# Second layer's experts add their weighted rows onto the stored output with scatters, in place of a stage that gathers them

### What is the reference?

```python
def _moe_forward(x, Wr, br, W1, b1, W2, b2):
    routing = softmax(x @ Wr.T + br)
    sel_w, sel_idx = top_k(routing, 2)
    sel_w = sel_w / sum(sel_w, axis=-1, keepdims=True)
    combine = zeros((N, E)).at[arange(N)[:, None], sel_idx].add(sel_w)
    h = gelu(einsum('nd,edf->enf', x, W1) + b1[:, None, :])
    y = einsum('enf,efd->end', h, W2) + b2[:, None, :]
    return einsum('ne,end->nd', combine, y)
...
x = x + _moe_forward(layernorm(x), ...)
```

### What does the change do?

`combine1` and `slot_out` are gone. `finish_layer1` stores x to the output beside the normalised rows, which now lie in `routed_rows`, 512 features and eight gate weights a row; `route1` computes and stores the weights, a row number for each slot (empty slots get spare rows of the output behind row N), and for each tile how many scatters must have landed before its own: all those of earlier experts. In `experts1` VectorE copies the gates out of the gathered rows and picks the tile's, ScalarE multiplies y by it, and GpSimd scatters y with addition onto the output. SyncE turns the landing of the scatters into the count that GpSimd and VectorE wait for. GpSimd issues the gathers for two rounds on, when x has been copied out of PSUM, ahead of a round's scatters.

```diff
@@ finish_layer1
-                    sp.dma_start(k.hn_rows.rearrange("(i j p) d -> i p j d", j=TB, p=P)[n], xn[:, :, :]).then_inc(xn_stored, 16)
-                sp.wait_ge(zero_stored, 16)
+                    sp.dma_start(blocks(k.routed_rows[:, 0:D])[n], xn[:, :, :]).then_inc(xn_stored, 16)
+                    sp.dma_start(blocks(k.out[0:NPAD])[n], k.x[:, n * TB:(n + 1) * TB, :]).then_inc(x_stored, 16)
                 sp.wait_ge(xn_stored, 16 * NB)
+                sp.wait_ge(x_stored, 16 * NB)
...
@@ route1
+                v.tensor_tensor(tmp[:, :, :], oh[:, 0], bcast_last(k.weights[:, :, 0], E1), ALU.mult)
+                chain(v.tensor_tensor(combine[:, :, :], oh[:, 1], bcast_last(k.weights[:, :, 1], E1), ALU.mult))
+                v.tensor_tensor(combine[:, :, :], combine[:, :, :], tmp[:, :, :], ALU.add).then_inc(combine_ready, 1)
...
+                v.memset(begins[:, 0, 0:1], 0.0)
+                chain(v.tensor_tensor(begins[:, 0, 1:], te[0:1, 1:], te[0:1, 0:MT - 1], ALU.not_equal))
+                chain(v.tensor_tensor(begins[:, 0, :], begins[:, 0, :], k.iota[0:1, 0:MT], ALU.mult))
+                chain(v.tensor_tensor_scan(begins[:, 1, :], begins[:, 0, :], begins[:, 0, :], 0.0, ALU.max, ALU.max))
+                v.tensor_scalar(k.scatter_after[:, :], begins[:, 1, :], float(TB), None, ALU.add)
...
+                v.tensor_tensor(k.slot_rows[:, :], lane_f[:, :], empty[:, :], ALU.add)
...
+                act.wait_ge(combine_ready, 1)
+                act.dma_start(k.routed_rows[:, D:].rearrange("(t p) e -> p t e", p=P), combine[:, :, :]).then_inc(combine_stored, 16)
+                act.wait_ge(combine_stored, 16)
...
@@ experts1
             def _(sp):
-                rows = k.slot_out[0:MT * P].rearrange("(t p) d -> t p d", p=P)
-                sp.sem_inc(y_free, TB)
+                sp.sem_inc(landed, TB)
                 with sp.Fori(0, R) as i:
                     for j in range(TB):
-                        sp.wait_ge(y_done, i * TB + (j + 1 + TB))
-                        sp.dma_start(rows[i * TB + j], y[:, j, :]).then_inc(y_stored, 16)
-                    sp.wait_ge(y_stored, i * (16 * TB) + 16 * TB)
-                    sp.sem_inc(y_free, TB)
+                        sp.wait_ge(added[j], i * 16 + 16)
+                        sp.sem_inc(landed, 1)
 
             @block.gpsimd
             def _(pool):
-                for n in range(MT):
-                    if n >= TB:
-                        pool.wait_ge(turned, n + 1)
-                    pool.indirect_dma_start(xin[:, n % TB, :], None, k.hn_rows[:, :],
+                def gather(n):
+                    pool.indirect_dma_start(xin[:, n % TB, :], None, k.routed_rows[:, :],
                                             bass.IndirectOffsetOnAxis(k.slot_tokens[:, n:n + 1], 0)).then_inc(x_loaded[n % TB], 16)
+
+                def scatter(n):
+                    wait_here(pool, landed, pool.value_load(k.scatter_after[0:1, n:n + 1], min_val=TB, max_val=MT + TB), passed)
+                    pool.wait_ge(y_scaled, TB + n + 1)
+                    pool.indirect_dma_start(k.out[:, :], bass.IndirectOffsetOnAxis(k.slot_rows[:, n:n + 1], 0),
+                                            y[:, n % TB, :], None, compute_op=ALU.add).then_inc(added[n % TB], 16)
+
+                for n in range(TB):
+                    gather(n)
+                for i in range(R):
+                    for n in range(i * TB + 2 * TB if i else TB, min(MT, i * TB + 3 * TB)):
+                        pool.wait_ge(x_t_ready, n + 1)
+                        gather(n)
+                    for j in range(TB):
+                        scatter(i * TB + j)
...
+                        v.tensor_copy(gates[:, j, :], xin[:, j, D:])
                         v.tensor_copy(x_t[:, j, :, :].rearrange("p c n -> p (c n)"), k.ps[j][:, :]).then_inc(x_t_ready, 1)
...
+                    dve.wait_ge(y_scaled, i * TB + TB)
+                    for j in range(TB):
+                        ins = v.tensor_copy(gate[:, j:j + 1], gates[:, j, bass.ds(expert[j], 1)])
+                    ins.then_inc(gate_ready, 1)
                     if not last:
+                        dve.wait_ge(gate_ready, i + 1)
                         take(i + 1)
                     for j in range(TB):
                         dve.wait_ge(y_ready, i * TB + (j + 1))
-                        dve.wait_ge(y_free, i * TB + (j + 1))
+                        dve.wait_ge(landed, i * TB + (j + 1))
...
             def _(act):
+                act.sem_inc(y_scaled, TB)
...
+                    act.wait_ge(gate_ready, i + 1)
+                    for j in range(TB):
+                        act.wait_ge(y_done, i * TB + (j + 1 + TB))
+                        nc.scalar.activation(y[:, j, :], y[:, j, :], ACT.Copy, scale=gate[:, j:j + 1]).then_inc(y_scaled, 1)
...
-def combine1(k, out):
...
@@ build
-        k.slot_out = dram("slot_out", ((MT + 2) * P, D))
+        k.routed_rows = dram("routed_rows", (NPAD, D + E1))
+        k.out = out
...
-                stage(combine1, out)
```

More of the change, by code:

```diff
@@ L71 @@
 MT = (2 * N + E1 * (P - 1)) // P
-CB = 6
 NEVER = 9999.0
 assert TBLK * 2 + GS == GC and all(len(a) == GC + GS for a in TURNS_AT) and HT * H <= P and HT * 2 == NT
-assert NT % TB == 0 and MT % TB == 0 and NT % CB == 0 and NGR < WORD and GP <= P and J == 2 and PQ * Q0 == CAP and NG >= NGR and P * CH * GC * J == EPAD
+assert NT % TB == 0 and MT % TB == 0 and NGR < WORD and GP <= P and J == 2 and PQ * Q0 == CAP and NG >= NGR and P * CH * GC * J == EPAD
 class Chain:
@@ L1355, in finish_layer1 @@
         x_t = k.alpha[:, 0:KC * BT].rearrange("p (c n) -> p c n", c=KC)
-        zeros = k.alpha[:, KC * BT:KC * BT + D]
         shift = sb("shift", [P, NT], F32)
@@ L1359, in finish_layer1 @@
         xn_stored = sem("xn_stored")
-        loaded, zeroed, zero_stored, chain_sem, hn_ready, x_ready, xn_ready, x_turned, turn_copied, scored = (
-            sem(n) for n in ("loaded", "zeroed", "zero_stored", "chain", "hn_ready", "x_ready", "xn_ready", "x_turned",
+        loaded, x_stored, chain_sem, hn_ready, x_ready, xn_ready, x_turned, turn_copied, scored = (
+            sem(n) for n in ("loaded", "x_stored", "chain", "hn_ready", "x_ready", "xn_ready", "x_turned",
                              "turn_copied", "scored"))
@@ L1370, in _ @@
                 sp.dma_start(gw[:, :, :], I["L1_ffn_WrT"].rearrange("(c p) n -> p c n", p=P)).then_inc(loaded, 16)
-                sp.wait_ge(zeroed, 1)
-                sp.dma_start(k.slot_out[MT * P:].rearrange("(c p) d -> p c d", p=P), zeros.unsqueeze(1).to_broadcast([P, 2, D])).then_inc(zero_stored, 16)
+                blocks = lambda rows: rows.rearrange("(i j p) d -> i p j d", j=TB, p=P)
                 for n in range(NB):
                     sp.wait_ge(xn_ready, n + 1)
-                    sp.dma_start(k.hn_rows.rearrange("(i j p) d -> i p j d", j=TB, p=P)[n], xn[:, :, :]).then_inc(xn_stored, 16)
-                sp.wait_ge(zero_stored, 16)
+                    sp.dma_start(blocks(k.routed_rows[:, 0:D])[n], xn[:, :, :]).then_inc(xn_stored, 16)
+                    sp.dma_start(blocks(k.out[0:NPAD])[n], k.x[:, n * TB:(n + 1) * TB, :]).then_inc(x_stored, 16)
                 sp.wait_ge(xn_stored, 16 * NB)
-            @block.gpsimd
-            def _(pool):
-                nc.gpsimd.memset(zeros, 0.0).then_inc(zeroed, 1)
+                sp.wait_ge(x_stored, 16 * NB)
             @block.vector
@@ L1852, in route1 @@
         tile_at = sb("tile_at", [P, MT], F32)
+        spare_row = sb("spare_row", [P, MT], F32)
+        combine = sb("combine", [P, NT, E1], F32)
+        begins = sb("begins", [1, 2, MT], F32)
         te = sb("te", [P, MT], F32)
@@ L1863, in route1 @@
         lane_f = sb("lane_f", [P, MT], F32)
+        empty = sb("empty", [P, MT], F32)
+        combine_ready, combine_stored = sem("combine_ready"), sem("combine_stored")
         br_loaded, chain_sem, passed, to_act, from_act, to_pe, from_pe, consts = (
@@ L1881, in _ @@
                 g.iota(tile_at[:, :], pattern=[[P, MT]], base=0, channel_multiplier=0, allow_small_or_imprecise_dtypes=True)
+                g.iota(spare_row[:, :], pattern=[[P, MT]], base=N, channel_multiplier=1, allow_small_or_imprecise_dtypes=True)
                 g.iota(dump[:, :], pattern=[[P, 2]], base=MT * P, channel_multiplier=1, allow_small_or_imprecise_dtypes=True).then_inc(consts, 1)
@@ L1944, in _ @@
                     chain(v.scalar_tensor_tensor(slot_f[:, :, s], inv[:, :], dump[:, s:s + 1], slot_f[:, :, s], ALU.mult, ALU.add))
-                v.memset(k.token_slots[:, NT:, :], 0)
-                v.tensor_copy(k.token_slots[:, 0:NT, :], slot_f[:, :, :])
                 chain(v.tensor_copy(slot_i[:, 1, :], slot_f[:, :, :].rearrange("p t s -> p (t s)")))
@@ L1953, in _ @@
                 chain(v.tensor_scalar(named[:, :, 0, :], high, k.pid[:, 0:1], None, ALU.mult))
-                tile = k.iota_bf[:, 0:NT].unsqueeze(2).unsqueeze(3).to_broadcast([P, NT, 2, MT])
```

(31 more changed lines are left out.)

### Where does the old version spend its time?

The page is one execution under the profiler, slowest core; times in us unless marked ns, Lnnn a source line. Parts: engine busy times, 40 slices in busy tenths (PEclk is TensorE's granted clock), DMA queues, the critical chain, the costliest instruction groups (busy, mean ns, idle before and its releaser), DMA issues. The chain is left out here.

```text
span 3724.9 us, 37926 instructions
## 1 busy us (share of the span) xinstructions
PE 2880.1 (77%) x9194; PEld 1386.2 (37%) x9195; DVE 2141.4 (57%) x3396; ACT 611.7 (16%) x1083; POOL 1619.3 (43%) x1595
## 2 busy tenths in 40 slices
PE   5988638988886881499998598925988887649980
PEld 2444312222223551255553244512223322546660
DVE  5779786666654876633331404587666664754445
ACT  2100110000003650011111210012111110611110
POOL 0777027777760000144443077404777775002216
PEclk9999869999997875699999799967999998559995
DMA  4336227777761211055554537404777775143337
GB/s 155 87 98 117 87 63 211 210 210 211 210 190 52 77 68 68 21 138 144 142 141 99 145 89 160 128 7 126 211 210 211 210 211 150 73 165 127 126 104 249
DMA packets 330788, 512.22 MB, mean 138 GB/s; under 512 B 172499, under 2 KB 178115, under 8 KB 329999
## 3 DMA queue, kind: packets, MB, share of 16 engines
q0 software_dynamic: 113824, 311.79, 31.4%
q1 hardware_dynamic: 92975, 194.62, 14.9%
q10 hardware_dynamic: 123840, 3.94, 1.9%
HBM read 423.29 MB, written 86.92 MB: 137 GB/s over the span
## 5 line engine op out<-in xcount | busy, mean ns | idle before, releaser
L1049 PE MATMUL bank<-aggregate_zg,aggregate_onehot 128*128 x2112 | 1085.9, 640 | 167.0 <-DVE aggregate_zg L1019 95.0
L976 POOL DMA_INDIRECT aggregate_zg<-z_rows,src_groups x940 | 889.1, 946 | 657.1 <-POOLq L2239 334.9
L1019 DVE TENSOR_TENSOR aggregate_zg<-aggregate_zg,bank 128x1024 f32<-128x1024 f32 x470 | 573.9, 1221 | 467.6 <-DMA aggregate_zg<-z_rows,src_groups 467.1
L1049 PEld LDWEIGHTS bank<-aggregate_zg,aggregate_onehot 128*128 128x128 f32 x2112 | 348.4, 193 | 903.2 <-issue 896.8
L376 POOL DMA_INDIRECT front_d<-src_scores,src_chunks x320 | 321.5, 1005 | 188.6 <-issue 97.2
L1651 POOL DMA_INDIRECT exp_xg<-hn_rows,exp_gather_tok x64 | 71.7, 1120 | 536.0 <-DVE exp_gather_tok L1713 414.8
L672 PE MATMUL bank<-front_w,front_table 128*120 128x512 bf16 x960 | 242.6, 390 | 27.7 <-DVE front_w L549 27.7
L1795 PE MATMUL bank<-exp_w,exp_h_t 128*117 128x512 f32 x512 | 225.8, 595 | 0.7 <-ACT exp_h_t L1742 0.7
L959 ACT ACTIVATE acc<-bank 128x512 f32<-128x512 f32 x60 | 35.8, 597 | 1146.6 <-PE bank L1049 1146.6
L997 DVE TENSOR_TENSOR aggregate_onehot<-bank,columns 128x256 f32<-128x256 f32 x528 | 215.6, 417 | 0.0
L1662 POOL DMA_INDIRECT x_rows<-exp_y,exp_add_tok x64 | 137.0, 2141 | 165.0 <-DVE exp_y L1704 129.8
(11 more groups left out here) (398 smaller groups left out, 3518.8 us busy)
## 6 DMA issues: line engine op xcount, KB each, us to landing
exp_w<-in_L_ffn_w SPq DMA_DIRECT2D x32, 1024.0 KB, 7.7
slot_out<-exp_y SPq DMA_DIRECT2D x66, 256.0 KB, 2.0
z_rows<-front_z SPq DMA_DIRECT2D x60, 256.0 KB, 2.0
hn_rows<-fin_xn SPq DMA_DIRECT2D x20, 768.0 KB, 3.5
aggregate_zg<-z_rows,src_groups POOLq DMA_INDIRECT x940, 3.7
front_early<-src_key SPq DMA_DIRECT2D x16, 640.0 KB, 3.9
front_early<-src_tile SPq DMA_DIRECT2D x16, 640.0 KB, 4.6
front_edge<-src_key SPq DMA_DIRECT2D x16, 640.0 KB, 4.1
```

The source lines that it names most:

```text
L976: pool.indirect_dma_start(zg[:, r, j, :], None, k.z_rows[:, :], bass.IndirectOffsetOnAxis(k.src_groups[:, n:n + 1], 0)).then_inc(gathered[ ...
L1019: v.tensor_tensor(z, z, bcast_last(scales[:, at:at + J * H], DH), ALU.mult).then_inc(msg_ready, 1)
L1049: mm = nc.tensor.matmul(k.banks[:, bass.ds(bank, 1), :].rearrange("p a n -> p (a n)"), onehot[:, n % RING, j, :], zg[:, bass.ds(at, 1), j, ...
```

### How fast was the old version?

| what | before |
|---|---|
| median time | 3725.33 us (3722.9 to 3729.01, 3 runs) |
| the profiled execution's own time | 3727.02 us |
| its span | 3724.9 us |
| PE busy | 2880.1 us (77%) |
| DVE busy | 2141.4 us (57%) |
| POOL busy | 1619.3 us (43%) |
| mean granted clock of TensorE | 0.88 |

### Faster or slower?

Faster: a run takes 2.4% less time than it did.

The changed kernel takes 3631.25 us (median; 3627.75 to 3635.24, 4 runs) against 3724.11 us for the kernel before beside it: ratio 0.9755, 95% interval 0.9737 to 0.9773, or 92.9 us less. The profiled spans are 3633.5 and 3724.9 us, 91.4 us apart.

The account below looks back on a forecast made before the run. The prediction took TensorE to bound the expert stage and the combine stage alone to bound the end. Its terms, -97 + 10 + 16 + 6 + 6 = -59 us, gave 3666 us, range 3635 to 3705.

Parts of the forecast that it names:

- the main term: End of the kernel: removing the combine stage, which runs there alone, takes 97 us off.
- the scatters in the expert stage: Expert stage: 10 us over 22 rounds for third scatters, plus 16 us for waits at expert boundaries.
- storing x: Before the experts: the stores of x add 3 us.
- the extra routing: Routing: the extra vector operations add 3 us.
- 10 + 16 us: Expert stage: 10 us for third scatters landing about when their buffer is wanted, 16 us for waits at seven expert boundaries.
- the estimated 8: Expert stage, each round: three scatters, with the wait's value load and issue, take 8 us of GpSimd.
- about five waits that cost 3.5 us each: Seven expert boundaries: two in three fall inside a round and cost perhaps 3.5 us, 16 us in all.
- the prediction's strongest way to the other side: Expert stage: scatters land one after another every round, adding over 110 us, about 3750 us; slower overall given 0.08.
- The tail behind the last y: End of the expert stage: the last scatter lands some 6 us later than the last store did.

### Why was the forecast too slow?

The kernel became 92.9 us faster, 3631.25 us; the forecast was 59 us faster, 3666 us, with 3635 as the lowest time. The direction and the main term were right. The prediction charged 32 us to the stages ahead of the last y: 26 us for the scatters in the expert stage, 3 us for storing x and 3 us for the extra routing. In sum nothing of it came: between the two traces `finish_layer1`, `route1` and `experts1` together changed by -0.4 us (-2.2, +1.8 and 0.0).

**Main cause of the gain: the serial stage at the end is gone.** The prediction took its whole 97 us off, since nothing else ran beside it. That held: the stage's window was 97.15 us, and the old kernel with that stage left out, but all its other stores kept, took 3623.74 us against 3721.65 us. The work that replaced it goes where TensorE sets the pace, and 291.27 us of experts before stayed 291.25 us after.

**The step that failed: scatters priced inside the expert stage at 10 + 16 us; they cost nothing that shows.** The prediction took GpSimd for 11 to 12 us busy in a round (three tiles) of 12.7 us and expected the third scatter to land about when its y buffer is wanted again. Scatters in fact begin 1.9 us apart, the load of the wait's value adding nothing that shows, so three take 5.7 us and not the estimated 8; three gathers and three scatters fill about 9.5 us of a round, and a scatter lands after 4.9 us in place of the 6.2 us of layer 0's scatter, from which the estimate came. So GpSimd had 3.2 us to spare and no y waited in a plain round. At the changes of expert the prediction expected about five waits that cost 3.5 us each. Five came, of about 4 us, 20.0 us of GpSimd in all; their price was wrong. They ate GpSimd's idle time: with those waits taken out, every slot scattered to a row of its own, GpSimd stood 87.1 us before its gathers in place of 66.3, and the expert stage took 291.22 us against 291.25. With them in, VectorE waited 3.6 us for buffers, and TensorE waited for no y. The error is one of method: a wait on an engine with time to spare was charged as a wait of the engine that sets the pace.

**What the price rests on.** It is zero by a small margin, and the runs show two ways to lose it. With every scatter made to wait for the one before, rounds grew from 12.7 to 17.1 us, TensorE waited for y, and the kernel took 3725.9 us (one run): the prediction's strongest way to the other side (22 rounds of 18 us, about 3750 us) was the right mechanism, but only seven changes of expert ask for such a wait. With the gathers issued behind a round's scatters instead of ahead of them, TensorE waited 116.2 us for rows and the kernel took 3789.39 us, slower than the old one (ratio 1.0188, interval 1.0159 to 1.0218). The order was known from the change and the prediction gave it no price; it is worth about 158 us (3789.39 against 3631.25), more than the stage that was removed. GpSimd issues in order, the scatters have to wait for the round's own y, and the rows are wanted about 2 us after they land (an estimate from the changed kernel's trace). In both runs waiting is only part of the loss: TensorE's matmuls also took longer, by 31.6 and 46.3 us over the expert stage, at a lower granted clock (windows below).

**Smaller terms.** The tail behind the last y was forecast as 6 us and measured 5.2 (8.47 against 3.30 us); the landing times on which it leaned, 6.2 against 2.0 us, give 4.2 us by themselves. Routing was forecast as +3 and came to +1.8. Storing x beside the normalised rows was forecast as +3; `finish_layer1` took 103.4 us with it against 105.6 before; over the four other kernels that store x it lay between 101.9 and 105.8 us, so the stores cost nothing that stands out of that spread.

The Trainium skill, DMA: Bandwidth & Descriptors, section Rules for kernel authors, says that an accumulating DMA reads its destination and writes it later with nothing holding the bytes between, and that one should wait for the earlier DMA's semaphore. The waits at changes of expert keep to that. No run here let two scatters touch one row without a wait, so this case does not show what would be lost; it shows that the waits are free here.

### What carries over to other kernels?

A serial pass at the end that only gathers and adds can move into a stage bound by another engine, and it then costs its tail, not its work; price each added wait on the engine that sets the pace, and by the idle time of the engine that waits. On a queue that issues in order, put the requests that feed the bottleneck ahead of those that wait for its results, and look up when their data is wanted before calling the order harmless.

### What did the runs show of the hardware?

A scatter with addition occupies the DMA engines much longer than a store of the same bytes. Queues from 3360 to 3600 us (packets, MB, share of 16 engines), first before (q0 gathers, q1 stores of y), then after (q0 gathers and scatters):

```profile
...
q0 software_dynamic: 4560, 14.95, 22.3%
q1 hardware_dynamic: 8053, 14.67, 15.8%
...
```

```profile
...
q0 software_dynamic: 12613, 29.61, 68.7%
...
```

The bytes agree (14.95 + 14.67 against 29.61 MB). The stores took 15.8% of the engines; the scatters, if the gathers still take their 22.3%, about 46%, some three times as much, with a landing of 4.9 us against 2.0. The scatter differs from the store in the addition, in its row numbers and in the queue; no run here tells these apart.

The load of the wait's value before each scatter left no trace on GpSimd: in a plain round the three scatters begin 1.92 and 1.89 us apart with it (3486.07, 3487.99, 3489.88 us), and 1.93 and 1.88 us apart in the kernel without load and wait, whose slots go to rows of their own (3456.95, 3458.88, 3460.76 us).

Where TensorE had to wait, its granted clock was lower and its matmuls took longer. Windows of the expert stage, first gather to end of last y: the changed kernel, the kernel in which every scatter waits, and the kernel with the gathers behind the scatters.

```profile
...
core 0: us, PE busy (x) PEld busy (x) DVE busy (x) ACT busy (x) POOL busy (x), PEclk, DMA share, GB/s
...
3333.78:3625.03 291.25, 281.02 (x1188) 196.12 (x1188) 146.22 (x396) 102.50 (x153) 166.37 (x131) 0.97 0.65 117
...
```

```profile
...
3324.82:3707.00 382.18, 312.65 (x1188) 212.21 (x1188) 143.71 (x396) 100.31 (x153) 164.48 (x130) 0.91 0.49 89
...
```

```profile
...
3333.73:3776.00 442.27, 327.28 (x1188) 228.63 (x1188) 148.01 (x396) 101.88 (x153) 166.57 (x131) 0.84 0.42 77
...
3526.90:3530.00 3.10, 2.99 (x14) 2.96 (x15) 0.00 (x0) 0.00 (x0) 0.00 (x0) 0.50 0.17 58
...
```

The mean granted clock falls from 0.97 to 0.91 and 0.84, between the two levels of 1.2 and 2.4 GHz, and the same 1188 matmuls are busy for 281.0, 312.7 and 327.3 us; idle time is 10.2, 69.5 and 115.0 us. So about a third of what each run lost in this stage (31.6 of 90.9 us and 46.3 of 151.0 us) is longer matmuls at a lower clock and not standing still, as far as modelled busy times tell; no run held the clock up while TensorE waited. In the kernel with the gathers behind the scatters the twelve transposes that follow a wait of 4.74 us for rows took 2.81 us (at 3527.01) against 1.47 us in the changed kernel (at 3490.41); the granted clock there is 0.50 (last row), the lower level, in place of 1.00.
